# Routing of the second expert stage dealt out over the second 16-head attention's turns

**Trace summary.** One profiled execution on the slowest core, in us unless ns is written; L12 is line 12 of the kernel. 1 busy time (PEld: TensorE's weight loads), 2 busy tenths in 40 slices (PEclk: granted clock), 3 DMA queues, 4 the chain that ended last, 5 costly groups with the idle time before them and its releaser, 6 DMA issues.

```text
span 1105.7 us, 39621 instructions
## 1 busy us (share of the span) xinstructions
PE 920.6 (83%) x15683; PEld 782.4 (71%) x15683; DVE 748.1 (68%) x1939; ACT 456.3 (41%) x1249; POOL 479.6 (43%) x637
## 2 busy tenths in 40 slices
PE   2599999879679989999999999999995546199990
PEld 1377777657446668889998888999985545199990
DVE  6779999749834427899888766666654565256664
ACT  1256666535322304455555445454543000044440
POOL 2656666720200232334435344344441366546662
PEclk9889999969679988999999999999988555599995
DMA  7000000039730000000000000000000011468866
GB/s 259 0 1 1 0 0 0 1 124 388 218 69 0 0 0 17 15 14 14 15 17 16 7 4 1 0 0 0 0 3 3 22 49 47 148 183 250 254 198 229
DMA packets 37087, 71.00 MB, mean 64 GB/s; under 512 B 9142, under 2 KB 22767, under 8 KB 37016
## 3 DMA queue, kind: packets, MB, share of 16 engines
q1 hardware_dynamic: 32472, 61.57, 17.7%
q0 software_dynamic: 4544, 8.47, 2.2%
HBM read 41.35 MB, written 33.26 MB: 67 GB/s over the span
## 4 chain that ended last, share of the span: by engine, by line
PE 45%; issue 19%; DVE 15%; POOL 15%; DMA 2%; ACT 2%; POOLq 1%; SPq 0%; DVEq 0%; ACTq 0%
PE bank L1488 7%; POOL ys L648 6%; PE bank L1503 6%; PE quad L1442 3%; PE quad L1466 3%; PE quad L1345 2%; PE bank L1434 2%; DVE big L940 2%; POOL rstd L506 2%; DVE rowbuf L1152 2%; PE bank L1317 2%; PE quad L1348 1%; PE bank L1545 1%; POOL xs L640 1%; PE quad L1443 1%
## 5 line engine op out<-in xcount | busy, mean ns | idle before, releaser
L612 POOL TENSOR_TENSOR qm<-xT,hm 128x512 f32<-128x512 f32 x64 | 66.7, 1042 | 238.8 <-ACT xT L772 124.7
L1110 DVE TENSOR_REDUCE sm<-quad 128x8 f32<-128x1024 f32 (+1 forms) x128 | 117.2, 957 | 78.3 <-PE quad L1466 78.2
L747 ACT ACTIVATE probsT<-bank 128x512 f32<-128x512 f32 (+1 forms) x256 | 145.7, 595 | 19.3 <-PE bank L1503 19.0
L1503 PE MATMUL bank<-id_sb,big 128*128 128x128 f32 (+1 forms) x1024 | 147.5, 277 | 0.6 <-issue 0.4
L1503 PEld LDWEIGHTS bank<-id_sb,big 128*128 128x128 f32 (+1 forms) x1024 | 117.4, 142 | 3.8 <-issue 1.5
L1102 DVE TENSOR_TENSOR big<-quad,sm 128x1024 f32<-128x1024 f32 (+1 forms) x128 | 116.6, 952 | 0.0
L648 POOL DMA_INDIRECT ys<-ysl,ys_row x78 | 76.9, 985 | 49.5 <-issue 32.8
L1119 DVE RECIPROCAL rd<-bank 128x128 f32<-128x128 f32 x64 | 61.0, 954 | 44.7 <-ACT ysb L766 44.6
L640 POOL DMA_INDIRECT xs<-rowbuf,xs_row x64 | 61.9, 968 | 43.7 <-DVE xs_row L1196 26.3
L506 POOL TENSOR_TENSOR rstd<-st_v,neg_half 128x8 f32<-128x8 f32 (+1 forms) x14 | 36.2, 2586 | 96.6 <-DVE st_v L857 96.6
L1488 PE MATMUL bank<-probsT,ones 128*32 128x64 f32 (+1 forms) x4096 | 72.5, 222 | 6.4 <-issue 6.4
(11 more groups left out here) (260 smaller groups left out, 2126.1 us busy)
## 6 DMA issues: line engine op xcount, KB each, us to landing
xs<-rowbuf SPq DMA_DIRECT2D x34, 520.0 KB, 6.6
ctx_sb<-wpack SPq DMA_DIRECT2D x39, 450.0 KB, 4.1
xr<-xs SPq DMA_DIRECT2D x39, 130.0 KB, 3.1
ctx_sb<-in_ctx SPq DMA_DIRECT2D x4, 768.0 KB, 8.7
ctxT_s<-in_ctxT SPq DMA_DIRECT2D x32, 96.0 KB, 1.9
x_sb<-in_x SPq DMA_DIRECT2D x4, 512.0 KB, 7.3
feat_T<-ys SPq DMA_DIRECT2D x4, 512.0 KB, 6.4
ctx_sb<-ys SPq DMA_DIRECT2D x4, 512.0 KB, 7.2
```

Source lines behind the costliest of these rows:

```text
L612: nc.gpsimd.tensor_tensor(qm[s][:, :, :, :], xT[s][:, 256:384].rearrange("p (b q) -> p b q", b=2).unsqueeze(2).to_broadcast([P, 2, RH, S]) ...
L747: nc.scalar.activation(pT[(c - 1) % 2][0:keys, r * 512:(r + 1) * 512], T_ps[r % 2][0:keys, :], EXP).then_inc(d_pTs, 1)
L1110: v.tensor_reduce(top, scores, AX_X, MAX).then_inc(d_nmx, 1)
L1503: ins = nc.tensor.transpose(T_ps[r % 2][0:keys, m * P:(m + 1) * P], logits[:, m, :], ident_ap)
```

**Old kernel.**

| stretch, us | what runs | PE | DVE | ACT | POOL | PE clock | DMA GB/s |
|---|---|---|---|---|---|---|---|
| 340 to 395 | third layer's experts, most of them | 52.41 | 21.46 | 13.64 | 7.10 | 1.00 | 0 |
| 421 to 629 | fourth layer's turns | 202.67 | 181.99 | 109.30 | 83.17 | 0.99 | 15 |
| 629 to 848 | fifth layer's turns | 210.50 | 133.46 | 110.18 | 87.95 | 0.98 | 1 |
| 848 to 959 | sixth layer's routing | 49.62 | 61.55 | 6.89 | 63.98 | 0.50 | 50 |
| 959 to 1105.7 | its slots | 112.93 | 79.83 | 53.15 | 76.92 | 0.88 | 222 |

**Reference program.**

```python
# 3: one expert of 8 for each batch; y gets the expert's up-bias, times the gate
y = jnp.einsum('bsh,bhd->bsd', h, W_up[idx]) + b_up[idx][:, None, :]
return y * gate[:, None, None]
...
# 4, 5: attentions of 16 heads of 8 channels; 5 is over a batch's own tokens and a global token
attn = jax.nn.softmax(attn, axis=-1)
...
# 6: two experts of 8 for each token
router_logits = xf @ router_w.T
probs = jax.nn.softmax(router_logits, axis=-1)
topv, topi = jax.lax.top_k(probs, TOP_K)
mask = jnp.zeros_like(probs).at[jnp.arange(n)[:, None], topi].set(1.0)
probs = probs * mask
probs = probs / (probs.sum(axis=-1, keepdims=True) + 1e-09)
...
y = jnp.einsum('ne,ned->nd', probs, expert_out)
```

**Patch.** The router's work is given to the turns of the fifth layer, n = c - 32 counting from its first tile. In turn n one tile's rows are normed (tile n-9), transposed and multiplied with the router's weights (n-10), written twice into the row buffer (n-14) and sent (n-15, two indirect transfers a turn); every fourth turn a group of four tiles has its variances (from n=7), its powers (n=8), its choice (n=13) and its addresses (n=14) computed. ScalarE writes the rows in place of VectorE. The turns run on to n=46 in place of n=35. The logits and the ranks share a PSUM bank with the output projection, and one wider copy takes them out. The triangle, the ones and the choices are bf16 in place of float32. On VectorE, ScalarE and GpSimd the turns of the fifth layer are written out; TensorE keeps a loop, of four turns. The variances of the fifth layer's early 24 tiles at once are gone. In the third layer the bias matmul for each tile is gone: the bias rows of all batches are computed by one matmul, written to DRAM, read back spread over the tokens, and added to x by GpSimd. The core of the diff:

```diff
+RK = (G + 1) * E
+VAR_AT, POW_AT, ROW_AT, RT_AT, PICK_AT, RANK_AT, TABLE_AT, SEND_AT = 7, 8, 9, 10, 13, 14, 14, 15
+RT0 = 4
+ROUTED = SEND_AT + TILES
...
-            with pool.Fori(0, GROUP_TURNS) as t:
-                for s in range(2):
-                    g = 2 * t + s
-
-
-                    pool.wait_ge(c_h, 2 * CH0 * t + s + 1)
-                    nc.gpsimd.tensor_copy(ctok[s].rearrange("p (b q) -> p b q", q=S),
-                                          spread(coefT[:, bass.ds(g * 2 * G, 2 * G)], S)).then_inc(c_tok, 1)
+            pool.wait_ge(c_ub_in, 16 * 4)
+            for g in range(GROUPS):
+                half, at = 2 * g // GROUPS, g % (GROUPS // 2) * GW
+                nc.gpsimd.tensor_tensor(xt(g * G, G), xt(g * G, G), ub_rows[half][:, at:at + GW], ALU.add).then_inc(c_xb, 1)
...
+            sp.wait_ge(c_ub_sb, 1)
+            sp.dma_start(up_bias.rearrange("h (t c) -> t h c", c=C), ub_sb[:, :]).then_inc(c_ub_out, 16)
+            sp.wait_ge(c_ub_out, 16)
+            for i in range(2):
+                for h in range(2):
+                    sp.dma_start(ub_rows[i][h * S:(h + 1) * S, :],
+                                 up_bias[h:h + 1, i * TILES * C // 2:(i + 1) * TILES * C // 2].to_broadcast(
+                                     [S, TILES * C // 2])).then_inc(c_ub_in, 16)
...
             def pool_turn(t, c, k):
                 u = 2 * t + c
+                if k is None:
+                    router_power(c - TILES)
                 if alive(k, c + 2):
 
                     at, s = stage_of(k, c + 2), c % 2
@@ -618,7 +682,9 @@
                     tile = u - 3 - stage_of(k, c - 3) * TILES
                     pool.wait_ge(d_ys, u - 2)
                     pool.wait_ge(d_xb, u - 2)
-                    nc.gpsimd.tensor_tensor(xt(tile), xt(tile), ysb[(c - 3) % 2][:, :], ALU.add).then_inc(d_upd, 1)
+                    nc.gpsimd.tensor_tensor(xt(tile), xt(tile), ysb[:, y_slot(c), 0:C], ALU.add).then_inc(d_upd, 1)
+                if k is None:
+                    router_send(c - TILES)
...
+            def router_power(n):
+                g = group_at(n, POW_AT)
+                if g is not None:
+                    at = slice(g * G, (g + 1) * G)
+                    pool.wait_ge(f_var, g + 1)
+                    nc.gpsimd.tensor_tensor(rstd6[:, at], var6[:, at], neg_half[:, 0:G], ALU.pow).then_inc(f_pow, 1)
+
+            def router_send(n):
+                tile = tile_at(n, SEND_AT)
+                if tile is not None:
+                    g, j = tile // G, tile % G
+                    if tile == 0:
+                        pool.wait_ge(f_filled, 16 * (ROWS // P // BLANK))
+                    pool.wait_ge(f_dest, g + 1)
+                    pool.wait_ge(f_rb, tile + 1)
+                    for i in range(2 * j, 2 * j + 2):
+                        nc.gpsimd.indirect_dma_start(
+                            xs, bass.IndirectOffsetOnAxis(ap=xs_row[g % 3][:, i:i + 1], axis=0),
+                            rowbuf[g % 3][:, i * ROW:(i + 1) * ROW], None).then_inc(f_xs[g % 3], 16)
...
-            power_last(4)
-            pool.wait_ge(f_filled, 16 * (ROWS // P // BLANK))
-            for c in range(GROUPS):
-                b = c % 3
-                pool.wait_ge(f_dest, c + 1)
-                for j in range(2 * G):
-                    nc.gpsimd.indirect_dma_start(
-                        xs, bass.IndirectOffsetOnAxis(ap=xs_row[b][:, j:j + 1], axis=0),
-                        rowbuf[b][:, j * ROW:(j + 1) * ROW], None).then_inc(f_xs[b], 16)
...
+            def router_rows(n):
+
+                if has_logits(n):
+                    act.wait_ge(f_rt, n - RT0 + 1)
+                    nc.scalar.activation(xTr[n % 2][:, :], A_ps[:, 3 * P:4 * P], ID).then_inc(f_xT, 1)
+                g = group_at(n, TABLE_AT)
+                if g is not None:
+                    act.wait_ge(f_vec, g + 1)
+                    nc.scalar.activation(r_e[:, :, :], r_s[:, :, :], EXP).then_inc(f_exp, 1)
+                if RT0 - 1 <= n < ROW_AT:
+                    nc.scalar.activation(rx[n % 2][:, :], id_sb[:, :], ID).then_inc(f_rx, 1)
+                tile = tile_at(n, ROW_AT)
+                if tile is not None:
+                    act.wait_ge(f_nb, tile // G + 1)
+                    nc.scalar.activation(rx[n % 2][:, :], xt(tile), ID, bias=nb6[:, tile:tile + 1],
+                                         scale=rstd6[:, tile:tile + 1]).then_inc(f_rx, 1)
+                tile = tile_at(n, TABLE_AT)
+                if tile is not None:
+                    g, j = tile // G, tile % G
+                    if tile == 0:
+                        act.wait_ge(f_filled, 16 * (ROWS // P // BLANK))
+                    if g >= 3:
+                        act.wait_ge(f_xs[g % 3], 16 * 2 * G * (g // 3))
+                    for i in range(2):
+                        ins = nc.scalar.activation(rb[g % 3][:, j, i, 0:C], xt(tile), ID, bias=nb6[:, tile:tile + 1],
+                                                   scale=rstd6[:, tile:tile + 1])
+                    ins.then_inc(f_rb, 1)
+
+            def projected(t, c, k):
+
+                u, n = 2 * t + c, c - TILES
+                with_y, routed = alive(k, c - 3), k is None and (has_logits(n) or has_ranks(n))
+                if with_y or routed:
+                    lo, hi = y_cols(n, with_y) if k is None else (0, C)
+                    act.wait_ge(d_y, u - 2)
+                    if alive(k, c - 5):
+                        act.wait_ge(d_upd, u - 4)
+                    nc.scalar.activation(ysb[:, y_slot(c), lo:hi], O_ps[:, 2 * P + lo:2 * P + hi], ID).then_inc(d_ys, 1)
+
             def act_turn(t, c, k):
                 u = 2 * t + c
+                if k is None:
+                    router_rows(c - TILES)
                 if alive(k, c + 1):
                     s, at = (c + 1) % 2, stage_of(k, c + 1)
                     act.wait_ge(d_turned, u + 2)
@@ -759,11 +857,7 @@
                                              ID).then_inc(d_xT, 1)
                 if alive(k, c - 1):
                     exponential(u, c, k, 0)
-                if alive(k, c - 3):
-                    act.wait_ge(d_y, u - 2)
-                    if alive(k, c - 5):
-                        act.wait_ge(d_upd, u - 4)
-                    nc.scalar.activation(ysb[(c - 3) % 2][:, :], O_ps[:, 2 * P:2 * P + C], ID).then_inc(d_ys, 1)
+                projected(t, c, k)
...
+            def router_variance(g):
+
+                at = slice(g * G, (g + 1) * G)
+                a_, b_, c_, d_ = [buf[:, 0:G] for buf in (st_a, st_b, st_c, st_d)]
+                src = st[:, at, :]
+                link(v.memset(a_, 0.0))
+                v.tensor_tensor(a_, src[:, :, 1], src[:, :, 4], ADD)
+                v.tensor_tensor(b_, src[:, :, 1], src[:, :, 4], SUB)
+                link(v.tensor_tensor(c_, src[:, :, 2], src[:, :, 5], ADD))
+                v.tensor_scalar(mean6[:, at], a_, 0.5, None, MUL)
+                link(v.scalar_tensor_tensor(d_, b_, 0.25, b_, MUL, MUL))
+                link(v.scalar_tensor_tensor(a_, c_, 1.0 / C, d_, MUL, ADD))
+                v.tensor_scalar(var6[:, at], a_, *ONCE, MUL, ADD).then_inc(f_var, 1)
...
+            def chosen_pair():
+                chosen(0, r_l, True)
+                link(v.scalar_tensor_tensor(r_2[:, :, :], r_oh[:, :, 0, :], NEG, r_l, MUL, ADD))
+                chosen(1, r_2[:, :, :], False)
+                v.tensor_tensor(r_m[:, :, :], r_oh[:, :, 0, :], r_oh[:, :, 1, :], ADD).then_inc(f_m, 2)
...
+            def addressed(g):
+                b = g % 3
+                if g == 0:
+                    dve.wait_ge(f_filled, 16 * (ROWS // P // BLANK))
+                if g >= 3:
+                    dve.wait_ge(f_xs[b], 16 * 2 * G * (g // 3))
+                v.tensor_copy(rb[b][:, :, :, C], codes[:, g * G:(g + 1) * G, :])
+                dve.wait_ge(f_exp, g + 1)
+                link(v.tensor_reduce(r_z[:, :], r_e[:, :, :], AX_X, ADD))
+                link(v.tensor_tensor(r_p[:, :, :, :], r_oh[:, :, :, :], each_choice(r_e[:, :, :]), MUL))
+                link(v.tensor_reduce(r_k[:, :, :], r_p[:, :, :, :], AX_X, ADD))
+                link(v.tensor_reduce(r_z2[:, :], r_k[:, :, :], AX_X, ADD))
+                link(v.scalar_tensor_tensor(r_z[:, :], r_z[:, :], 1e-9, r_z2[:, :], MUL, ADD))
+                link(v.reciprocal(r_rc[:, :], r_z[:, :]))
+                v.tensor_tensor(rb[b][:, :, :, C + 1], r_k[:, :, :], spread(r_rc[:, :], 2), MUL)
+                n = RANK_AT + G * g
+                dve.wait_ge(d_ys, TILES + n - 2)
+                ranked = ysb[:, y_slot(TILES + n), C + E:C + E + RK]
+                link(v.tensor_tensor(r_d[:, :, :], ranked[:, 0:G * E].rearrange("p (j e) -> p j e", e=E),
+                                     carry[:, :].unsqueeze(1).to_broadcast([P, G, E]), ADD))
+                v.tensor_tensor(carry[:, :], carry[:, :], ranked[:, G * E:RK], ADD)
```

(184 more changed lines are left out.)

56 lines of the change are left out of this document (3 added, 53 removed).

**Effect.** The kernel now needs 5.1% less time.

The kernel takes 1050.43 us (median of four runs, 1048.23 to 1052.33), beside 1106.51 before: the ratio is 0.9491, with a 95% interval from 0.9461 to 0.9521. The profiled execution took 1048.23 us, its span is 1046.4.

The account below looks back on a forecast made before the run. TensorE was taken to bound the second 16-head stage, with the routing alone behind it, and to be busy 52.4 of 55 us in the first expert stage: 1106.5 - 71 - 3 - 13 + 19 + 2 = 1040.5 us, between 1020 and 1066.

Parts of the forecast that it names:

- the routing no longer stands alone behind the attention: Between attention's end and last routed row: of 113 us about 42 remain, so 71 us are saved.
- the rows of 13 tiles would be left unsent: At the attention's end: some 13 tiles unsent, 26 transfers of 0.96 us and 0.30 us of issue, 33 us.
- The 3 us kept back for a late power: Behind the attention: about 3 us for the late power and queued loads, within the 42 us left.
- The bias: First expert stage: bias matmuls, 15.5 us of busy TensorE, leave; 2 us kept back for the DRAM round trip, 13 saved.
- The price in the fifth layer: Second 16-head stage: router matmuls add 19 us on TensorE and lumps 2 us; the split-up power saves 3 us.
- The matmuls themselves: Router matmuls on full-clock TensorE: transposes and logits halve to 12 us, bf16 ranks take 7, together 19 us more.
- The 3 us for the large power: On the chain at 809: the power over 24 tiles, 4.2 us, becomes small ones, saving 3 us.
- the 2 us for VectorE's lumps: VectorE's turns: some 58 us of small operations in lumps of 2.5 to 2.8 us, nearly absorbed by idle; 2 us added.
- The rival: In-order VectorE or GpSimd work delays every turn, 6.2 to about 10 us; kernel 1140 us; chance of slower 0.03.

**Why the prediction was right, and where a step missed.**

The forecast was 1040 us with a range of 1020 to 1066, and 1050.43 came out.

**The main cause: the routing no longer stands alone behind the attention.** This was forecast with 71 us, and it measured 77.0: between the last tile's statistics and the landing of the last routed row lay 113.3 us before and 36.2 after. The step that the rows of 13 tiles would be left unsent at the attention's end was right: 26 transfers at 1.26 us, then the landing, fill the 36 us. The 3 us kept back for a late power (GpSimd's operation that turns variances into reciprocal roots) and queued loads were not needed; the power ran between transfers, and the first of the 26 began before the last statistics. The new bias alone took the kernel to 1094.17 us (ratio 0.9867), so, if the parts add, the rest of the gain, a ratio of 0.962 or some 42 us, is the moved routing, net of its price.

**The bias.** Forecast 13 us; the fourth layer starts 16.3 us earlier, the fifth 14.0. The removed matmuls, 15.5 us of busy TensorE, bound the third layer as the step said. With the bias changed alone, 16.4 us are gained at the fourth layer's start, and 11 us are left at the slots. Three more kernels with the same third layer gained 12.7 to 13.7 us at the fourth layer's start and 10.1 to 12.8 at the fifth's, so that 13 lies within what this step gives, and 16.3 at its upper end.

**The price in the fifth layer was the step that was mis-sized.** The forecast put 19 us of TensorE and 2 us for VectorE's operations, which come in lumps, against 3 us from the removed large power: 18 us net. Measured are 23.9 us between the first and the last masked queries (GpSimd's operation that marks each turn), and 6.7 us more from there to the last tile's statistics, 30.7 in all. Three things are in it, of 7.4, 16 and 6.7 us.

- The forecast priced only the matmuls, and put nothing for where they stand. The router's transposition heads the TensorE turn, and the program has it wait for ScalarE's copy of the values out of the same PSUM bank; in the turn at 745 us that copy ends at 745.74 and the transposition starts at 745.85. TensorE idled 0.21 us in each turn. With the transposition behind the scores and nothing else changed, the steady turn fell from 6.95 to 6.71 us, 7.4 us over 31 turns, and the kernel to 1039.39 us; the rest of that fall is not this wait. The Trainium skill (PSUM — Partial Sum Buffer, "Terms") says that two engines on one bank and quadrant at once are a collision, colliding reads returning wrong data, so the order had to be kept. The kernel keeps it in every run; none of them shows a collision.
- The matmuls themselves came out near their sum, with other parts: 6.71 - 6.19 = 0.52 us a turn, 16 us over 31 turns, against 19. One lone transposition took 0.23 to 0.26 us, not the 0.14 that halving its row gave (4.5 us of the forecast, some 8 in truth); the logits about 0.22, as forecast; the ranks of a group in bf16 0.20 us, 1.6 in all in place of 7.
- The way out of the last four tiles was not in the forecast: 6.7 us. The output projection now shares one copy with the router's logits and ranks, so it waits for them. The timeline at the last tile, after and then before:

```profile
861.56 0.80 PE L1667 MATMUL bank<-wo,oT 128*128 128x128 f32 x2 [1.60 <-DVE oT L1291]
862.15 0.43 PE L1625 MATMUL bank<-wr,xTr 128*128 128x8 f32 x2
864.49 0.21 PE L1632 MATMUL bank<-r_m,upper 128*128 128x32 bf16 x1 [1.90 <-DVE r_m L1222]
...
864.90 0.32 ACT L844 ACTIVATE ysb<-bank 128x176 f32<-128x176 f32 x1 [1.47 <-PE bank L1636]
...
865.30 0.45 POOL L685 TENSOR_TENSOR x_sb<-x_sb,ysb 128x128 f32<-128x128 f32 x1 [2.12 <-ACT ysb L844]
...
867.01 0.28 DVE L1295 BATCH_NORM_STATS2 stats<-x_sb 128x6 f32<-128x128 f32 x1
```

```profile
848.66 0.80 PE L1523 MATMUL bank<-wo,oT 128*128 128x128 f32 x2 [1.75 <-DVE oT L1121]
849.49 0.28 ACT L766 ACTIVATE ysb<-bank 128x128 f32<-128x128 f32 x1 [2.27 <-PE bank L1523]
...
850.33 0.29 DVE L1125 BATCH_NORM_STATS2 stats<-x_sb 128x6 f32<-128x128 f32 x1 [1.33 <-POOL x_sb L621]
```

The projection L1667 is done at 862.4 us, but the copy follows the ranks, which wait 1.90 us for VectorE's choice, a chain of 13 small operations. The sum is then in x at 865.75 us, and the statistics, in order behind VectorE's address operations, start only at 867.01. From the start of the projection to the statistics are 5.5 us in place of 1.7, which is 3.8 of the 6.7; the other 2.9 lie ahead of it, where TensorE has stalls of 1.25 and 1.16 us against one of 0.73 before. This is read from the traces, and was not tried apart.

**Two small terms.** The 3 us for the large power cannot be seen in the changed kernel. The power over 24 tiles, 4.17 us on GpSimd at 809 us, is gone, but the turns that are not steady cost as much in all as before: 202.16 - 31 x 6.191 = 10.2 us before, 226.11 - 31 x 6.953 = 10.6 after, with other stalls in its place. The kernel with the transposition behind the scores has fewer and shorter ones there: its irregular turns cost 213.05 - 31 x 6.714 = 4.9 us, and the last three turns, at which the large power stood, 1.8 us above steady ones, before 5.3. So that step may well be right, and hidden here by stalls; it was not tried apart. Of the 2 us for VectorE's lumps nothing shows in the steady turns.

**The rival did not come.** It was that VectorE's or GpSimd's new work, done in order, would delay every turn, to about 10 us; a steady turn took 6.95. VectorE's lumps fit: turns with and without a choice or addresses are 6.86 to 7.08 us alike. GpSimd's transfers fit as well: one more operation of 1.00 us behind them left the turn at 6.96 us. Two more transpositions on TensorE lengthened it by 0.19 us, in turns with and without transfers alike. So TensorE paces the turns of the fifth layer, though the chain of waits runs over GpSimd there.

**What to carry to other kernels.**

Work that waits in short steps behind a stage can go into the turns of a stage that another engine bounds, and pays there what it adds to that engine, to its waits and to the stage's way out: here 77 us of waiting cost 31, of which 16 were new work of the pacing engine. Ask of each operation that is added to the pacing engine not only how long it runs but what it waits for where it stands; the same operation a microsecond later in the order took the growth of the turn from 0.76 to 0.52 us. And a chain of waits that runs over an engine does not prove that it paces: where two engines meet closely, add a known cost to each and see which of them the turn follows.

**What the runs showed of the hardware.**

TensorE stalls for 0.5 to 1.4 us in the midst of a run of equal matmuls, with the reason "issue" in the profile. The steady turns have no such stall, only those beside a loop's start or end; from 600 to 870 us there are 5 over 0.4 us before (4.4 us in all) and 11 after (10.4 us).

They go with loads of instructions. The changed kernel's DMA packets on queue q8, 16 KB each (number, MB, share), in the turns up to 676 us, in the steady ones to 816 us, where the queue has none, and behind:

```profile
q8 instruction: 13, 0.21, 1.4%
```

```profile
q0 software_dynamic: 768, 1.60, 3.4%
q14 instruction: 6, 0.05, 0.1%
```

```profile
q8 instruction: 9, 0.15, 1.2%
```

In the six traces of this case there are 53 such stalls between 600 and 870 us, and every one ends 1.2 to 1.6 us after the end of a packet on q8, though these packets come some 4.5 us apart where they come at all. Not every packet has a stall: in the changed kernel 25 packets stand beside 11 stalls. So TensorE most likely waits there for its own written-out instructions, while the turns that run in its loop load none. This is read from the traces; no run changed the code's length or place alone.

Behind some stalls the granted clock fell. In the changed kernel, first the timeline of TensorE, then the stretches around it:

```profile
666.25 1.09 PE L1590 MATMUL bank<-probsT,vm 65*32 65x64 f32 x60
...
668.67 0.25 PE L1590 MATMUL bank<-probsT,vm 65*32 65x64 f32 x2 [1.33 <-issue]
```

```profile
655.00:667.30 12.30, 11.81 (x322) 10.65 (x321) 6.35 (x13) 7.32 (x23) 5.24 (x10) 1.00 0.02 4
668.60:677.00 8.40, 8.33 (x113) 7.87 (x114) 3.30 (x12) 3.73 (x11) 2.64 (x4) 0.59 0.01 3
677.00:690.00 13.00, 12.77 (x383) 11.77 (x378) 8.02 (x16) 7.24 (x24) 5.09 (x10) 1.00 0.00 0
```

TensorE had been busy 11.8 of 12.3 us, stood for 1.33 us, and then ran mostly at its lower level, 1.2 GHz, for 8.4 us; that turn took 10.38 us in place of 6.95, and another, behind a stall at 818 us, 9.89. In the kernel with the transposition behind the scores ten such stalls, 0.5 to 1.4 us long and 8.5 us in all, left the clock at 1.00 throughout the fifth layer. So kernels that differ by a line can gain or lose some 5 us by where such stalls fall, which is as much as a small change is worth; the mean of many steady turns is the surer measure. Why some stalls bring the clock down and others do not stays open.

A transposition of 128x128 float32 at full clock took 0.11 us behind another one and 0.23 to 0.26 us alone between other matmuls.
